# One stage for routing, slots and scatter; stores by groups; row statistics taken in the attention

## The diff under test

`route` and `place` become one stage, `prepare`. It works in 16 turns of 2 batches; means and roots of all 32 batches are finished at once, from statistics in a tile `row_stats` that the attention before filled: `measure` takes them right behind each `add_out`, in L1x and in L3x. VectorE normalises straight into `kept`, which TensorE transposes. The transposed rows and the logits have two PSUM buffers each; in layer 1 the router product takes 8 columns in place of 128. The key products of L2x begin in turn 4, one a turn, with 4 more before the token counts; the weights `wk` are loaded first, under a semaphore of their own. `rows_in` is filled with zeros once, in L1x, by 19 DMAs of 4 tiles behind context loads 6 to 24; layer 3 finds finite rows there. `combine` has a list for SP: a group's 512 KB are stored when VectorE is done with it, and `last_stores` is gone. Several loops are written out. The core of the diff:

```
-    def __init__(self, core, group, name="ln"):
+    def __init__(self, core, group, name="ln", stats=None):
         self.group = group
-        self.stats = core.sb(name + "_stats", [P, group, 6])
...
+        self.row_stats = ctx.enter_context(nc.sbuf_tensor("row_stats", [P, BATCH, 6], F32))
...
+    def load_columns(self, sp, phase, at, to, loaded):
+        sp.dma_start(self.stores[SIDE[phase]][:, at:to], self.dram["p_" + phase][:, at:to]).then_inc(loaded, 16)
...
-def last_stores(nc, sh):
-    stored = nc.alloc_semaphore("out_stored")
-    with nc.Block() as block:
-        @block.sync
-        def _(sp):
-            for q in range(4):
-                b = BATCH // 4
-                sp.dma_start(sh.dram["out"][q * b:(q + 1) * b].rearrange("b s d -> s b d"),
-                             sh.x[:, q * b:(q + 1) * b, :]).then_inc(stored, 16)
-            sp.wait_ge(stored, 64)
...
+            def measure(b):
+
+                dve.wait_ge(banks.emptied("proj"), banks.until_emptied("proj", b))
+                detach_wait(dve)
+                dve.bn_stats(sh.row_stats[:, b.n, :], sh.x[:, b.n, :]).then_inc(measured, 1)
...
                     add_out(r.plus(-1))
+                    if masked:
+                        measure(r.plus(-1))
...
+        ZEROS, ZERO_TILES = 19, (SLOT_TILES + TILES_AHEAD) // 19
...
-            following(Turn(0, 2))
-            with sp.Fori(0, AHEAD) as i:
-                for s in (3, 4):
-                    following(Turn(i, s))
-            following(Turn(0, BATCH - 1))
+            tiles = sh.dram["rows_in"].rearrange("(j p) d -> p j d", p=P)
+            sp.wait_ge(zero_set, 1)
+            for b in range(2, BATCH):
+                following(Turn(0, b))
+                if 6 <= b < 6 + ZEROS:
+                    at = (b - 6) * ZERO_TILES
+                    sp.dma_start(tiles[:, at:at + ZERO_TILES, :],
+                                 zero[:, :].unsqueeze(1).broadcast_to([P, ZERO_TILES, D])).then_inc(zeroed, 16)
+            sp.wait_ge(zeroed, ZEROS * 16)
...
+            pool.memset(zero[:, :], 0.0).then_inc(zero_set, 1)
...
+                    measure(b.plus(-1))
...
-            dve.wait_ge(banks.emptied("proj"), banks.until_emptied("proj", Turn(0, BATCH - 1)))
+            measure(Turn(0, BATCH - 1))
+            dve.wait_ge(measured, BATCH)
...
-        route(nc, sh, phase, w, c, kept, lg, rows_in, next_phase)
-        place(nc, sh, phase, c, lg[:, :, :], gate, slot, share, expert, kept, rows_in, next_phase)
+        prepare(nc, sh, phase, w, c, lg[:, :, :], gate, slot, share, expert, kept, rows_in, next_phase)
...
+def prepare(nc, sh, phase, w, c, lg, gate, slot, share, expert, kept, rows_in, next_phase):
...
+    E, G = 8, 2
     TURNS = BATCH // G
-    T = G * P
-    E = 8
+    TILES = SLOT_TILES + TILES_AHEAD
+    keys_ahead = next_phase == "L2x"
+    LW = E if keys_ahead else P
...
+        norm = Norm(core, BATCH, stats=sh.row_stats)
...
+        xnT = core.sb("xnT", [P, KT, G * P])
+        X = core.ps("X", [P, 2, KT, G * P])
+        L = core.ps("L", [P, 2, BANK])
+        R, C = (X[:, k, :, :].rearrange("p k t -> p (k t)")[:, 0:BATCH * E] for k in range(2))
...
+        KEYS_FROM = 4
+
+        def keys_of(t):
+            return max(0, t - KEYS_FROM), max(0, t + 1 - KEYS_FROM)
+
+        ROUTE_KEYS = keys_of(TURNS)[0]
+        COUNT_KEYS = ROUTE_KEYS + 4
...
+                sh.load_columns(sp, next_phase, KEY_COLUMNS, 2 * KEY_COLUMNS, wk_loaded)
                 load(1)
+                sh.loads[next_phase] = 32
+                for at in (0, 2 * KEY_COLUMNS):
+                    sh.load_columns(sp, next_phase, at, KEY_COLUMNS if at == 0 else columns(next_phase), sh.loaded[next_phase])
...
+            def empty_rows(t):
+                act.wait_ge(turned, t + 1)
+                if t:
+                    act.wait_ge(routed, t)
+                act.activation(xnT[:, :, :], X[:, t % 2, :, :], ACT.Copy).then_inc(xT_ready, 1)
...
+            empty_rows(0)
+            for t in range(TURNS):
+                if t + 1 < TURNS:
+                    empty_rows(t + 1)
+                empty_keys(*keys_of(t))
...
+            def turn_rows(t):
+                pe.wait_ge(xn_ready, t + 1)
+                if t >= 2:
+                    pe.wait_ge(xT_ready, t - 1)
+                for k in range(KT):
+                    for j in range(G):
+                        mm = pe.transpose(X[:, t % 2, k, j * P:(j + 1) * P], kept[:, t * G + j, k * P:(k + 1) * P], c["ident"])
+                mm.then_inc(turned, 1)
+
+            def logits(t):
+                pe.wait_ge(xT_ready, t + 1)
+                if t >= 2:
+                    pe.wait_ge(logits_out, t - 1)
+                for j in range(G):
+                    for k in range(KT):
+                        mm = pe.matmul(L[:, t % 2, j * LW:(j + 1) * LW], xnT[:, k, j * P:(j + 1) * P], w["wg"][:, k, 0:LW],
+                                       start=(k == 0), stop=(k == KT - 1))
+                mm.then_inc(routed, 1)
+
+            def project_keys(first, end):
...
+            turn_rows(0)
+            for t in range(TURNS):
+                if t + 1 < TURNS:
+                    turn_rows(t + 1)
+                logits(t)
+                project_keys(*keys_of(t))
+            project_keys(ROUTE_KEYS, COUNT_KEYS)
...
+                project_keys(COUNT_KEYS, HALVES * KTILES)
...
+            def add_bias(t):
+                dve.wait_ge(routed, t + 1)
+                dve.tensor_tensor(lg[:, t * G:(t + 1) * G, :], L[:, t % 2, 0:G * LW].rearrange("p (j e) -> p j e", j=G)[:, :, 0:E],
+                                  w["bg"].unsqueeze(1).broadcast_to([P, G, E]), ALU.add).then_inc(logits_out, 1)
+
+            sh.wait_params(dve, phase)
+            norm_steps = Steps(dve, norm_step, 0)
+            norm.finish(dve, norm_steps)
+            for t in range(TURNS):
+                for b in range(t * G, (t + 1) * G):
+                    last = norm.apply(dve, kept[:, b, :], sh.x[:, b, :], b)
+                last.then_inc(xn_ready, 1)
+                if t >= 2:
+                    add_bias(t - 2)
+            add_bias(TURNS - 2)
+            add_bias(TURNS - 1)
+            dve.wait_ge(logits_out, TURNS)
...
+        @block.sync
+        def _(sp):
+            for t in range(TURNS):
+                rows = slice(t * G, (t + 1) * G)
+                sp.wait_ge(step, (t + 1) * 3)
+                sp.dma_start(sh.dram["out"][rows].rearrange("b s d -> s b d"), sh.x[:, rows, :]).then_inc(stored, 16)
+            sp.wait_ge(stored, TURNS * 16)
```

More of the change, by code:

```diff
@@ L1776, in place @@
-def place(nc, sh, phase, c, lg, gate, slot, share, expert, kept, rows_in, next_phase):
-    E = 8
-    TILES = SLOT_TILES + TILES_AHEAD
-    with ExitStack() as ctx:
-        core = Core(nc, ctx, phase + "place")
+        core = Core(nc, ctx, phase + "prepare")
+        norm = Norm(core, BATCH, stats=sh.row_stats)
         big = lambda name: core.sb(name, [P, BATCH, E])
-        rest, marks, chosen, place_, sums, more = (big(n) for n in ("rest", "marks", "chosen", "place", "sums", "more"))
+        rest, marks, chosen, place_, sums = (big(n) for n in ("rest", "marks", "chosen", "place", "sums"))
```

160 lines of the change are left out of this document (43 added, 117 removed).

## What the kernel has to compute

```
x = x + L1_performer(layernorm(x), ctx)      # 16 heads, 64 random features
x = x + L1_experts(layernorm(x))             # 8 experts, top 2 of each row, relu, inner layernorm
x = x + L2_attention(layernorm(x), ctx)      # 16 heads of 64
x = x + L2_ffn(layernorm(x))
x = x + L3_attention(layernorm(x), ctx)      # 16 heads, side bias, masks
x = x + L3_experts(layernorm(x))             # 8 experts, top 2, gated silu
# experts: logits = t @ Wg + bg; the best two of 8; their weights by softmax;
#          out(row) = w1 * expert_a(row) + w2 * expert_b(row)
```

## Where the time went without the edit

| | us |
|---|---|
| median of 3 runs | 3621.08 (3618.56 to 3623.73) |
| the profiled execution's own time | 3623.01 |
| its span, first to last instruction | 3621.2 |
| TensorE busy | 2969.1 (82%) |
| VectorE busy | 2351.7 (65%) |
| ScalarE busy | 1689.6 (47%) |
| GpSimd busy | 1213.0 (33%) |

### Profiler output for the unedited kernel

The page is one execution under the profiler, slowest core; times in us unless marked ns, Lnnn a source line. Parts: engine busy times, 40 slices in busy tenths (PEclk is TensorE's granted clock), DMA queues, the critical chain, the costliest instruction groups (busy, mean ns, idle before and its releaser), DMA issues. The chain is left out here.

```text
span 3621.2 us, 73997 instructions
## 1 busy us (share of the span) xinstructions
PE 2969.1 (82%) x23917; PEld 2108.0 (58%) x23926; DVE 2351.7 (65%) x5338; ACT 1689.6 (47%) x2884; POOL 1213.0 (33%) x1311
## 2 busy tenths in 40 slices
PE   5997899999979996999959999984564999715980
PEld 4886222323227885889947777772343777515970
DVE  5887666666435657134458888859996898733653
ACT  3774788888934441423314444433443666300110
POOL 1112455555513441630013333320002777342005
PEclk9998899999989997999979999996786999857995
DMA  3000445445422004722232111100003333412224
GB/s 101 16 14 26 118 123 132 120 125 125 121 83 91 14 15 163 272 99 71 71 108 60 54 48 55 54 31 1 0 0 129 112 110 117 137 55 83 91 90 128
DMA packets 197370, 304.12 MB, mean 84 GB/s; under 512 B 23808, under 2 KB 134528, under 8 KB 191104
## 3 DMA queue, kind: packets, MB, share of 16 engines
q1 hardware_dynamic: 184816, 268.49, 24.1%
q0 software_dynamic: 12432, 34.10, 2.9%
HBM read 215.46 MB, written 78.64 MB: 81 GB/s over the span
## 5 line engine op out<-in xcount | busy, mean ns | idle before, releaser
L2308 ACT ACTIVATE params<-L0f_Z,params 128x1024 f32<-128x1024 f32 x512 | 532.6, 1113 | 84.0 <-PE L0f_Z L2364 83.8
L2285 POOL TENSOR_TENSOR L0f_mixed<-L0f_mixed,L0f_gated 128x512 f32<-128x512 f32 x240 | 332.0, 1383 | 291.7 <-DVE L0f_gated L2528 291.4
L2528 DVE SCALAR_TENSOR_TENSOR L0f_gated<-L0f_O,params 128x512 f32<-128x512 f32 x240 | 180.1, 750 | 223.9 <-PE L0f_O L2373 147.9
L2364 PE MATMUL L0f_Z<-params,L0f_w_stacked 128*128 128x512 f16 x1024 | 296.8, 388 | 34.1 <-ACT params L2308 23.3
L2373 PE MATMUL L0f_O<-params 128*32 128x512 f32 x2048 | 275.0, 609 | 0.4 <-ACT params L2308 0.4
L855 POOL TENSOR_TENSOR params<-params,L2x_recip_den 128x512 f32<-128x512 f32 x128 | 134.9, 1054 | 354.0 <-DVE L2x_recip_den L1110 353.6
L2364 PEld LDWEIGHTS L0f_Z<-params,L0f_w_stacked 128*128 128x128 f16 x1024 | 70.4, 98 | 289.9 <-ACT params L2308 266.2
L2008 ACT ACTIVATE L1ftiles_hidden<-L1ftiles_H,L1ftiles_b_tile 128x128 f32<-128x128 f32 x292 | 83.2, 368 | 196.3 <-PE L1ftiles_H L2031 196.3
L849 POOL DMA_INDIRECT L2x_gathered<-rows_out_dram,L1f_slots x64 | 63.8, 998 | 288.3 <-POOLq L136 256.3
L1554 DVE TENSOR_TENSOR L1x_products<-L1x_S,const_sb 128x512 f32<-128x512 f32 x128 | 82.5, 686 | 109.8 <-PE L1x_S L1464 109.8
L2031 PEld LDWEIGHTS L3ftiles_H<-L3ftiles_rowsT,L3ftiles_w_tile 128*128 128x128 f32 x1168 | 143.3, 195 | 7.4 <-DVE L3ftiles_rowsT L2059 2.0
(11 more groups left out here) (510 smaller groups left out, 7597.6 us busy)
## 6 DMA issues: line engine op xcount, KB each, us to landing
params<-gates_dram SPq DMA_DIRECT2D x512, 128.0 KB, 3.3
params<-side_dram SPq DMA_DIRECT2D x32, 1024.0 KB, 4.9
keysT_dram<-L1fplace_keysT SPq DMA_DIRECT2D x32, 512.0 KB, 3.4
params<-keysT_dram SPq DMA_DIRECT2D x32, 512.0 KB, 4.0
rows_in_dram<-L1froute_zero SPq DMA_DIRECT2D x2, 4864.0 KB
L1ftiles_rows<-rows_in_dram SPq DMA_DIRECT2D x76, 128.0 KB, 2.0
rows_in_dram<-L3froute_zero SPq DMA_DIRECT2D x2, 4864.0 KB
L3ftiles_rows<-rows_in_dram SPq DMA_DIRECT2D x76, 128.0 KB, 2.0
```

What stands on the lines that cost most here:

```text
L2285: pool.tensor_tensor(acc[:, b.slot, m % KT, :], acc[:, b.slot, m % KT, :], tmp[:, m % 2, :], ALU.add).then_inc(mixed, 1)
L2308: act.activation(hid[:, n % 4, :, :], Z[:, n % 2, :, :], ACT.Gelu, bias=w["b1"][:, n // 4:n // 4 + 1]).then_inc(hid_ready, 1)
L2364: mm = pe.matmul(Z[:, n % 2, s, :], w1s[:, e, :], stack[:, b.slot, t, 2 * half + s, :], start=True, stop=True)
L2528: dve.scalar_tensor_tensor(out=out, in0=O[:, m % 2, :], scalar=w["b2"][:, e:e + 1], in1=gb[:, e % AHEAD, m % KT, :], op0=ALU.add, op1=ALU. ...
```

## On the chip

New time over old: 0.9872, so faster.

The changed kernel takes 3574.67 us (median of 4 runs, 3570.30 to 3577.62) beside 3619.82 us for the kernel before on the same chip: a ratio of 0.9872, 95% interval 0.9860 to 0.9883. A second measurement gave 3573.91 against 3621.54 us, 0.9870 (0.9853 to 0.9887). The prediction was 3574.3, so the time was met to 0.4 us. The difference was met less closely: 46.8 us were forecast, 45.2 and 47.6 us lie between the medians of the two measurements, and 48.6 us between the spans of the two traces. Two of the terms were each 3.9 us off, in opposite directions, and the experiments are mostly about these two.

The account below looks back on a forecast made before the run. Stages chained by barriers: layer 3's routing bound by no engine, layer 1's placing ended by key products. Terms -16.7 + 0.5, -21.7 + 0.5, +1.5, -10.9 = -46.8 us, from 3621.1 to 3574.3 us; range 3562 to 3595.

Parts of the forecast that it names:

- The start of the loops: Both preparing stages: the loop's start does not move; 0.5 us is added at the end of either attention.
- Layer 3's loop: Layer 3's preparing stage: 5 turns at the low clock, 11 at the high; 36.6 us to the choice, stage -16.7 us.
- Layer 1's loop: Layer 1's preparing stage: turns 0 to 3 take 11.4 us, 12 key turns 29.4; choice at 1429.3 instead of 1438.56.
- rival (a): Both preparing loops: gaps bring the low clock level for two thirds of their turns, 3598 us; chance 0.12.
- Behind the loop: Layer 1 after the choice: 4.0 us hole gone, scatter and keys end near 1538.4 instead of 1560.14, stage -21.7 us.
- The measuring steps: Both attentions: 0.52 us a turn, covered by VectorE's idle time; nothing in L1x, 1.5 us taken in L3x.
- rival (b): L3x: the measuring step is not covered, 16.6 us in place of 1.5, so 3589.4 us; chance 0.17.
- Rival (c): Both attentions: each measuring step delays the turn by more than 0.75 us, so the change is slower, 3639 us; chance 0.02.
- Rival (d): Layer 1's preparing stage: early keys shorten nothing, only 9.3 of 21.7 us remain, 3587 us; chance 0.05.
- The zeros: L1x: 19 fills of 512 KB, each ahead of the next context load; taken as nothing.
- The end: Output stores: seven groups stored beside the gathers, one remains after VectorE is done; -10.9 us, ends -9 and -12.

## Review

### Why the prediction was right, and where it was not

**The start of the loops**: predicted unmoved plus 0.5 us. From the last addition to the first transposes it was 6.96 us before and 7.60 after in layer 3: right.

**Layer 3's loop**: 36.6 us predicted from the first transposes to the choice, 32.5 measured. The step that was mis-sized is the number of turns at the low level: 5 taken, one and a part measured, and those take 2.62 and not 2.95 us, as TensorE's groups overlap. The turn at the high level was 1.91 (1.8 to 1.85 predicted; logits 1.16 for 1.03). The stage gained 3.9 us more than the sum said.

**Layer 1's loop**: 43.0 predicted, 45.85 measured, and 0.8 us later to start. The first four turns took 10.5 us (11.4 predicted), the next four, with keys and still at the low level, 17.2 instead of 9.8, the last eight 16.4 to the choice instead of 20.2. The step that failed is "router products of 8 columns cost their weight loads alone ... I take 0.93": close to their duration at the high level (0.96), and the wrong question. I asked only what the narrower product takes itself, and let the gapless stream stand as a reason for the high level ("the key products fill them in layer 1"). The stream was gapless and the level low. The wide products show the price of this one part of the change: 9.6 us of stage. The argument of rival (a) failed in the same way: it looked for danger in the loop's pauses, and the run with longer pauses shows none there. What it feared came in layer 1 without them: eight of the 16 turns stood at the low level.

**Behind the loop** all but one thing went as predicted: 6.5 us from the choice to the counts, 12.8 from them to the scatter, the hole of 4.04 us gone, the two chains within 1.4 us of each other. The exception is the fall of the level behind the counts: "112 products at 0.865 = 96.9 us" took 98.5, a cost of 1.7 us that the sum had at nothing, because the same products had stayed at the high level before. The next stage started 4.6 us later than predicted: 3.6 from the choice, 1 from the keys (the 1.7, less what the other pieces of that chain were shorter than taken). Less the 0.5 us that the sum had booked at the attention's end and 0.2 by which that end lay later, these are the 3.9 us that are missing in layer 1, and they cancelled layer 3's.

**The measuring steps**: 1.5 us taken in L3x, 0 measured (rival (b), 0.17, is out); "0.52 fits with 0.16 to spare" reads 0.05 to 0.14 in the trace, and doubling the step shows that the room was indeed nearly used up. **Rival (c)** needed 0.75 us a step in both attentions; L1x didn't move even with two. **Rival (d)** is out as a whole, since the stage gained 17.3 us and not 9.3, but what it names exists: in one of the two traces of the changed kernel no hole stands among the key products, in the other late key stores hold TensorE up for 1.3 us. **The zeros**: nothing in L1x, and their place in the queue is worth 8 to 9 us in layer 1's stage, with pieces of 1 KB. The prediction had that as a condition (`wk` lands before its first use), not as a gain, since in the kernel before the keys began later. **The end**: -11.3 for -10.9. The Trainium skill (DMA: Bandwidth & Descriptors, section Bandwidth) advises batches of 1 MiB or more; the eight stores of 512 KB took 3.3 us each to landing and cost the last stage nothing that these runs can tell.

That the time fell within 0.4 us of the forecast is luck: two mis-sized terms of 3.9 us each cancelled, the traces differ by 1.8 us more than the sum says (L3x and the end), and the kernel before measured 3619.82 us here where the prediction started from 3621.1. The mechanisms were right except for the clock in layer 1, in the loop and behind the counts.

### What to carry to other kernels

Where a change makes a matmul narrower, look at the granted clock of the stretch and not only at the product's duration: the narrow product's group was 0.1 us shorter, its turn no shorter at the high level, and at the low level it lasted 0.7 us (layer 3) to 2.1 us (layer 1) more. Where a wait goes from a stage, read which chain ends it then: three key products moved into a pause gained until the scatter was last. A sum of right size can hide terms that cancel, so cut both traces at the same marks and compare term by term.

### What the runs showed of the hardware

Two loops with the same transposes and the same number of products were granted different levels when only the products' width was changed: 128 columns, high from the second turn or the third on (layer 3; layer 1 with the wide router); 8 columns, low for all 16 turns (layer 3 with the narrow router, 43 us; layer 1 without keys), with TensorE recorded busy 25.00 of 25 us. Pauses of 0.31 and 0.79 us a turn left the high level alone. Behind a single pause of 2.3 to 2.4 us and the counts it fell for 3.4 us in eight traces of eleven. With 8 columns and four products of 256 columns a turn the level rose after three or four such turns (1413.5 and 1416.9), and after one or two where TensorE had stood still for 15.7 or 31.8 us ahead of them; why there is open. Which property of the wider product counts, its columns or what it computes in them, no run here takes apart.

While the same 9.7 MB of zeros were written, the DMA engines moved 217 GB/s with pieces of 256 B (first line) and 347 GB/s with pieces of 1 KB (second line, the kernel before):

```profile
1400.00:1426.00 26.00, 0.00 (x0) 0.00 (x0) 0.00 (x0) 0.00 (x0) 0.00 (x0) 0.50 1.04 217
```

```profile
1386.00:1401.00 15.00, 10.22 (x56) 8.99 (x56) 11.83 (x54) 2.08 (x3) 3.12 (x3) 0.73 1.04 347
```
